# Cross attention of a two-layer decoder: keys on partitions, 256 queries moving, extra tokens as columns, layer 1 in one pass

## The chip, the cores and the metric

The kernel runs on the 8 cores of one Trainium2 chip, and no core waits for another. Each core has 64 of the 512 query positions of each of the 4 batches, 256 tokens in all, and reads the whole context. The metric is the device time in microseconds of the slowest core, as the median of several executions.

## The reference

Two pre-norm decoder layers run on `x` (4 x 512 x 256), each with self attention, cross attention over a context of 1601 keys of width 192, and a mixture of 8 experts. What changes here is the cross attention:

```
q = (x @ W_q) split into heads of 64        # 8 heads in layer 0, 16 in layer 1
k = context @ W_k ; v = context @ W_v
sim = q k^T * 64^-0.5                       # layer 0: masked keys get the lowest float
out = softmax(sim) v ; x += out @ W_o + b_o
```

Layer 0's mixture takes its gates from token 0 of each batch, so each core also carries these 4 extra tokens (`ALL` = 260) through layer 0.

## The kernel before

A head's keys are never formed. `cross_queries` multiplies each pair of heads' queries by W_k, so that scores are products of a query of width 192 with the raw context; likewise probabilities are first multiplied with the raw context (`values`), and the sums are turned and multiplied by W_v (`back`, `project`). Every operand of TensorE is split into a high and a low part in float32r (`TH`/`TL`, `NA`'s two halves, `QA`/`QL`/`QC`/`QD` against `A`/`BL`/`CM`/`DM`) for float32 accuracy.

`cross(layer, halves, ...)` does layer 0 in one pass and layer 1 in two, each over 8 heads (4 pairs): `cross_queries`, then `cross_blocks`, then `cross_output`. `cross_blocks` runs over blocks: one batch and one pair of heads, 128 queries on the partitions. Layer 0 has a fifth block per batch, with 8 rows: one extra token for each of 8 heads. So there are 20 blocks in layer 0 and 2 x 16 in layer 1.

A block: `scores` fills four banks of 402 keys with five matmuls each (L968; the first has 65 rows, mask included). VectorE's `least` reduces the banks to the row's extreme (L1109, L1144), ScalarE takes the exponential from the banks with that as bias and sums it (L1073, `PR`). TensorE turns `PR` in 13 tiles of 128 (L983), ScalarE lifts a group of four to `TH` (L1043), VectorE subtracts for `TL` (L1104). `values` multiplies the 13 tiles with `NA` (L997, 384 columns, L998, 192 columns). `UL` (L1082), `US` (L1151), `back` (L1005, L1006), `UT` (L1086, L1087, L1155, L1156), `project` (L1017) and the copies to `OT` (L1117, L1118) end it, one to two blocks later.

Each engine has its own queue, written out as a loop over blocks, and runs it strictly in order; semaphores join them. On TensorE a block's scores, the turns of the block before and its values alternate, so that two blocks are under way. The context of a batch comes in four loads of up to 804 KB (`load_context`) and is split in five parts, the high ones on ScalarE (`split_high`, L686 to L693) and the low ones on GpSimd (`split_low`, L702 to L714), while the batch before is at work; layer 1 does so twice. Between layer 1's passes stand `cross_output` (L1176 to L1198) and the second `cross_queries` (L798 to L871).

Elsewhere, self attention (L404 to L563) has an expert product spread through it: ScalarE, GpSimd (L367) and VectorE (L529) split weights there that lie in SBUF.

Of the kernel before, what the change touches and what calls it, by code (L numbers as in the profile page):

```python
# [12 lines left out]
P = 128  # L13
# [13 lines left out]
CH = 402  # L27
KP = 4 * CH
# [14 lines left out]
NH = (KT + 1) // 2  # L43


def rows_of(kt):
    return min(P, S2 - kt * P)


def raw(ap):  # L50
    return ap.bitcast(F32)


class Core:
# [540 lines left out]
    def cross(self, layer, halves, tiles, after=None, finish=None):  # L595

        extra = layer == 0  # L600
        with self.room() as sb:
            g = self.g = {}
            for n in ("A", "BL", "CM", "DM"):
                g[n] = sb(n, [P, 2, KP], F32R)
            g["NA"] = sb("NA", [P, 2, KT, 2 * CC], F32R)
            g["raw_in"] = sb("raw_in", [P, 2, KP])
            g["mask"] = sb("mask", [DH + 1, KP], U8)
            for n in ("QA", "QL", "QC", "QD"):
                g[n] = sb(n, [P, B, PAIRS, P], F32R)
                g[n + "0"] = sb(n + "0", [P, B, HG], F32R)  # L610
            g["WV"] = sb("WV", [P, 2, 2, HG * DH], F32R)
            g["OT"] = sb("OT", [P, PAIRS, ALL])
            g["WO"], g["BO"] = sb("WO", [P, PAIRS, C]), sb("BO", [P, C])
            W3 = [P, CK, (TT + 1) * P]
            HT = sb("HH", W3, F32R), sb("HL", W3, F32R)
            for half in range(halves):
                with self.room() as sb2:
                    WQR, WKR = sb2("WQR", [P, CK, HG * DH]), sb2("WKR", [P, PAIRS, C])

                    def ahead(sp):  # L620
                        self.load_queries(sp, layer, half, WQR, WKR)
                        if half == 0:
                            self.load_first(sp, layer)

                    if half == 0:
                        with self.room() as sb3:
                            self.norm(tiles, HT[0], sb3("Hn", [P, TT + 1, C]), ahead, HT[1])
                    else:
                        self.cross_output(layer, extra, ahead)
                    self.cross_queries(layer, half, HT, extra, WQR, WKR)  # L630
                last = half + 1 == halves
                self.cross_blocks(layer, extra, B if last else B + 1, after if last else None)
# [1030 lines left out]
```

## Time and profile before

| | |
|---|---|
| median of 3 runs | 1027.28 us (1026.48 to 1030.46) |
| span of the profiled execution, slowest core | 1025.1 us (cores 1010.3 to 1025.1) |
| TensorE matmul, weight load | 823.7 us (80%), 738.2 us (72%) |
| VectorE, ScalarE, GpSimd | 542.2 us (53%), 475.0 us (46%), 267.0 us (26%) |
| read from HBM | 69.34 MB, 72 GB/s |

The profiled execution's own time is known only by its span; the median lies 2.2 us above that. PE is TensorE's matmuls, PEld its weight loads, DVE VectorE, ACT ScalarE, POOL GpSimd. Matmul records overlap, as matmuls are pipelined, so the distance from start to start tells what one costs. PEclk is the granted clock as a share of 2.4 GHz.

### The profile page before, as it was taken

How to read it: one execution, taken by the hardware profiler on the slowest of the kernel's cores; microseconds unless marked ns; L12 is line 12 of the kernel's file. 1: busy time of each engine (PE TensorE's matmuls, PEld its weight loads, DVE VectorE, ACT ScalarE, POOL GpSimd, SP SyncE). 2: the span in 40 equal slices, each digit the busy share in tenths (PEclk: the TensorE clock that was granted, in tenths of full speed). 3: DMA queues.
4: the chain of work that ended last, by engine and by line, in shares of the span. 5: the costliest groups of instructions: out<-in, count | busy, mean ns of one | idle time of the engine just before them, and what ended most of it. 6: DMA issues, size and time to landing. Idle time of an engine off the chain costs nothing. (4 is left out here: it accounts for less than half of the span.)

```text
span 1025.1 us, 14095 instructions; the slowest of 8 cores (1010.3 to 1025.1 us)
## 1 busy us (share of the span) xinstructions
PE 823.7 (80%) x4962; PEld 738.2 (72%) x4962; DVE 542.2 (53%) x1307; ACT 475.0 (46%) x958; POOL 267.0 (26%) x157
## 2 busy tenths in 40 slices
PE   2677777895489999999645359999996699999967
PEld 2666666674388888888533359999995699999955
DVE  5558767753535454554356435454553555555544
ACT  3354444531655555534210356656553465565430
POOL 0835233320632323100030245224230043241000
PEclk9889888897679999999777569999997699999986
DMA  7022544321532111000030432122111321210220
GB/s 216 1 57 82 151 141 119 113 73 45 173 112 69 51 65 51 1 1 1 2 123 1 146 115 86 57 89 81 35 51 44 103 83 60 88 51 16 68 82 11
DMA packets 42575, 74.71 MB, mean 73 GB/s; under 512 B 3781, under 2 KB 31946, under 8 KB 42506
## 3 DMA queue, kind: packets, MB, share of 16 engines
q1 hardware_dynamic: 42506, 73.81, 23.0%
q8 instruction: 41, 0.67, 0.3%
q14 instruction: 28, 0.23, 0.1%
HBM read 69.34 MB, written 4.46 MB: 72 GB/s over the span
## 5 line engine op out<-in xcount | busy, mean ns | idle before, releaser
L997 PE MATMUL banks<-NA,TH 128*128 128x384 f32 (+2 forms) x676 | 201.9, 365 | 0.0
L1104 DVE TENSOR_TENSOR TL<-banks,TH 128x512 fp32r<-128x512 f32 (+1 forms) x208 | 114.9, 553 | 115.8 <-ACT TH L1043 115.6
L1043 ACT ACTIVATE TH<-banks 128x512 fp32r<-128x512 f32 (+1 forms) x208 | 101.5, 490 | 151.1 <-PE banks L983 150.5
L998 PE MATMUL banks<-NA,TL 128*128 128x192 f32 (+2 forms) x676 | 170.8, 253 | 0.0
L1073 ACT ACTIVATE PR<-banks,mneg 128x804 f32<-128x804 f32 (+1 forms) x104 | 95.9, 927 | 82.1 <-DVE mneg L1144 82.1
L997 PEld LDWEIGHTS banks<-NA,TH 128*128 128x128 f32 (+2 forms) x676 | 122.7, 182 | 6.8 <-issue 1.1
L998 PEld LDWEIGHTS banks<-NA,TL 128*128 128x128 f32 (+2 forms) x676 | 124.8, 185 | 0.2
L1109 DVE TENSOR_REDUCE mx<-banks 128x2 f32<-128x804 f32 (+1 forms) x104 | 102.4, 985 | 27.9 <-PE banks L968 27.7
L968 PE MATMUL banks<-DM,QD 65*128 65x402 f32 (+1 forms) x208 | 92.4, 444 | 23.4 <-PEq L97 16.4
L983 PE MATMUL banks<-ident,PR 128*128 128x128 f32 (+2 forms) x676 | 107.2, 272 | 3.3 <-DVE UT L1156 2.5
L983 PEld LDWEIGHTS banks<-ident,PR 128*128 128x128 f32 (+2 forms) x676 | 84.2, 142 | 15.6 <-issue 7.4
L1151 DVE SCALAR_TENSOR_TENSOR US<-banks,rec,UL 128x192 f32<-128x192 f32 (+1 forms) x52 | 21.7, 417 | 136.5 <-ACT UL L1082 136.5
L714 POOL TENSOR_TENSOR NA<-raw_in,NA 128x1344 fp32r<-128x1344 f32 (+1 forms) x20 | 57.7, 2883 | 118.9 <-ACT NA L693 118.9
L702 POOL TENSOR_TENSOR BL<-raw_in,A 128x1608 fp32r<-128x1608 f32 x10 | 36.2, 3622 | 180.0 <-ACT A L686 180.0
L968 PE MATMUL banks<-A,QA 128*128 128x402 f32 (+1 forms) x208 | 75.4, 362 | 0.0
L968 PE MATMUL banks<-A,QL 128*128 128x402 f32 (+1 forms) x208 | 74.8, 360 | 0.0
L968 PE MATMUL banks<-BL,QA 128*128 128x402 f32 (+1 forms) x208 | 74.5, 358 | 0.0
L968 PE MATMUL banks<-CM,QC 128*128 128x402 f32 (+1 forms) x208 | 74.4, 358 | 0.0
L438 PE MATMUL banks<-SS,FS 128*128 128x256 f32 x384 | 62.5, 320 | 14.5 <-DVE SS L529 14.5
L438 PEld LDWEIGHTS banks<-SS,FS 128*128 128x128 f32 x384 | 56.3, 222 | 16.5 <-issue 16.5
L1017 PE MATMUL banks<-UT,WV 64*128 64x128 f32 (+3 forms) x312 | 53.3, 291 | 17.9 <-DVE TL L1104 10.8
L1017 PEld LDWEIGHTS banks<-UT,WV 64*128 64x128 f32 (+1 forms) x312 | 43.9, 193 | 31.2 <-issue 19.9
(253 smaller groups left out, 1579.6 us busy)
## 6 DMA issues: line engine op xcount, KB each, us to landing
raw_in<-in_ctxA SPq DMA_DIRECT2D x12, 804.0 KB, 4.8
raw_in<-in_ctxC SPq DMA_DIRECT2D x12, 804.0 KB, 4.4
first<-in_w_in SPq DMA_DIRECT2D x16, 512.0 KB, 6.4
second<-in_w_out1T SPq DMA_DIRECT2D x16, 512.0 KB, 7.4
raw_in<-in_ctxN SPq DMA_DIRECT2D x12, 672.0 KB, 4.0
raw_in<-in_ctxN SPq DMA_DIRECT2D x12, 576.0 KB, 3.7
we<-wep SPq DMA_DIRECT2D x16, 256.0 KB, 8.0
NA<-we SPq DMA_DIRECT2D x16, 256.0 KB, 4.6
```

Source lines behind the costliest of these rows:

```text
L438: last = pe.matmul(J[:, m * C:(m + 1) * C], FS[:, h % 2, u, k, m * P:(m + 1) * P], SS[:, h % 2, v, k, :], start=(i == 0 and m == 0 and k = ...
L702: ins = pool.tensor_tensor(g["BL"][:, s, :], x[:, 0, :], raw(g["A"][:, s, :]), ALU.subtract)
L714: ins = pool.tensor_tensor(low, src, raw(high), ALU.subtract)
L968: last = pe.matmul(bank[c][0:r, 0:CH], x, k, start=(i == 0), stop=(i == len(parts) - 1))
L983: last = pe.transpose(J[0:k, o:o + r], PR[0:r, n % 2, t * P:t * P + k], ident[0:r, 0:r])
L997: pe.matmul(J[0:r, 0:2 * CC], TH[0:k, t * r:(t + 1) * r], NA[0:k, b % 2, t, :], start=(t == 0), stop=False)
L998: last = pe.matmul(J[0:r, 0:CC], TL[0:k, t * r:(t + 1) * r], NA[0:k, b % 2, t, 0:CC], start=False, stop=(t == KT - 1))
L1017: last = pe.matmul(J[:, i * r:(i + 1) * r], WV[0:rr, u, k, p * P:(p + 1) * P], U[0:rr, v, k, :], start=(m == 0), stop=(m == len(products) ...
L1043: act.activation(TH[0:k, t0 * r:t1 * r], TB[i % 2][0:k, 0:(t1 - t0) * r], ACT.Copy).then_inc(high, 1)
L1073: act.activation(PR[0:r, n % 2, 2 * hf * CH:2 * (hf + 1) * CH].rearrange("p (c k) -> p c k", c=2), SBK[0:r, 2 * hf:2 * hf + 2, 0:CH], ACT. ...
L1104: dve.tensor_tensor(TL[0:k, t0 * r:t1 * r], TB[i % 2][0:k, 0:(t1 - t0) * r], raw(TH[0:k, t0 * r:t1 * r]), ALU.subtract).then_inc(low, 1)
L1109: dve.tensor_reduce(mx[0:r, n % 2, 2 * hf:2 * hf + 2], SBK[0:r, 2 * hf:2 * hf + 2, 0:CH], AX.X, ALU.min).then_inc(mx_done, 1)
```

## The change

Scores are now formed with the keys on the partitions and the queries as the moving side: a unit is one batch and two pairs of heads, 256 columns, and in layer 0 the last unit of a batch has 16 further columns, the extra tokens for its 8 heads. A unit goes through 13 key tiles in 7 steps of two (the last has one). ScalarE copies the scores to SBUF (`evacuate`, into a ring `SX` of 10 steps; in layer 0 it adds the mask as bias, one instruction a tile), and VectorE keeps the running maximum over tiles (`most`). At the unit's end that maximum is turned by TensorE, reduced, and turned back as a value spread over all partitions (`most`, `spread` in `other`, `take`). From 8 steps later on VectorE subtracts it (`lessen`), ScalarE takes the exponential twice, once rounded to `TH` and once in full, VectorE forms `TL` (`lower`), and two steps after that `values` uses both. The turns of the probabilities are gone. The row's sum comes from a column of ones in `NA`.

Layer 1 runs in one pass over all 16 heads: its context is loaded and split once, and there is one `cross_output`, over 8 pairs. Context comes in chunks of two key tiles through rings of three (`RAWS`), each chunk one step of ScalarE and GpSimd. GpSimd also does the final scaling (`scale`). The second load of the expert weights (`after(sp, 1)`) moves from `cross_output` into `cross_blocks`, behind the first.

```diff
     def cross_blocks(self, layer, NP, extra, after=None):
+        NG = NP // 2
+        NU2 = B * NG
+        S = NCH * NU2
+        MR = 1 if extra else 2
...
+            at = NCH * u
+            misc += [(at + NCH, 0, "most", u, 0), (at + NCH, 1, "spread", u, 0), (at + NCH + VLAG, 1, "back", u, 0), (at + NCH + VLAG + 1, 0, "back", u, 1),
+                     (at + NCH + VLAG + 1, 1, "project", u, 0), (at + NCH + VLAG + 2, 0, "project", u, 1)]
...
+            keys_at = {NCH * (NG * (q // NCH) - 1) + q % NCH + 1: q for q in range(NCH, B * NCH)}
+            context_at = {k + VLAG: q for k, q in keys_at.items()}
...
             @block.gpsimd
             def _(pool):
+                def scale(u, j):
...
+                    pool.tensor_scalar(US[0:r, x, 0:CC], UR[0:r, x, :], rec[0:r, x:x + 1], None, ALU.mult)
+                    pool.tensor_scalar(US[0:r, x, CC:2 * P], UR[0:r, x, P:CC], rec[0:r, x:x + 1], None, ALU.mult).then_inc(us_ready, 1)
...
+                    if k in keys_at:
+                        q = keys_at[k]
+                        pool.wait_ge(k_high, q - NCH + 1)
+                        self.keys_low(pool, q, k_low, q - NCH)
+                    if k in context_at:
+                        q = context_at[k]
+                        pool.wait_ge(n_high, q - NCH + 1)
+                        self.context_low(pool, q, n_low)
...
             @block.tensor
             def _(pe):
+                def scores(k):
...
+                    if k >= 2:
+                        pe.wait_ge(evac_done, k - 1)
...
+                        for n, (keys, x) in enumerate(parts):
+                            last = pe.matmul(banks[0:m, 2 * (k % 2) + j, 0:width(u)], keys, Q[:, b, x, cols], start=(n == 0), stop=(n == len(parts) - 1))
...
+                for k in range(STEPS):
+                    if k < S:
+                        scores(k)
+                    if (k, 0) in at_step:
+                        other(*at_step[k, 0])
+                    if 0 <= k - VLAG < S:
+                        values(k - VLAG)
+                    if (k, 1) in at_step:
+                        other(*at_step[k, 1])
 
             @block.scalar
             def _(act):
...
+                def exponential(k):
...
+                    act.wait_ge(sub_done, k + 1)
+                    if k >= THR:
+                        act.wait_ge(v_ready, k - THR + 1)
+                    act.activation(TH[0:m, k % THR, 0:n, 0:w], SX[0:m, k % SRING, 0:n, 0:w], ACT.Exp).then_inc(exped, 1)
+                    act.activation(SX[0:m, k % SRING, 0:n, 0:w], SX[0:m, k % SRING, 0:n, 0:w], ACT.Exp).then_inc(exped, 1)
...
+                    if 0 <= k - SLAG < S:
+                        exponential(k - SLAG)
+                    if k < S:
+                        evacuate(k)
+                    if (k, 0) in at_step:
+                        turned(*at_step[k, 0])
+                    if k in keys_at:
...
+                        self.keys_high(act, q, k_high)
...
             @block.vector
             def _(dve):
...
+                def most(k):
...
+                    dve.wait_ge(evac_done, k + 1)
...
+                        ins = dve.tensor_tensor(MX[0:m, 0:n, 0:w], MX[0:m, 0:n, 0:w], SX[0:m, k % SRING, 0:n, 0:w], ALU.max)
...
+                def lessen(k):
...
+                    if i == 0:
+                        dve.wait_ge(misc_done, place["spread", u, 0] + 1)
+                    x = SX[0:m, k % SRING, 0:n, 0:w]
+                    dve.tensor_tensor(x, x, MB[0:m, 0:w].unsqueeze(1).to_broadcast([m, n, w]), ALU.subtract).then_inc(sub_done, 1)
 
+                def lower(k):
...
+                    dve.tensor_tensor(TL[0:m, k % TLR, 0:n, 0:w], SX[0:m, k % SRING, 0:n, 0:w], raw(TH[0:m, k % THR, 0:n, 0:w]), ALU.subtract).then_inc(tl_done, 1)
...
+                for k in range(STEPS):
+                    u, i = unit_of(k - VLAG - NCH)
+                    if i == 0 and 0 <= u < NU2:
+                        for j in range(blocks(u)):
...
+                            dve.reciprocal(rec[0:r, n % 3:n % 3 + 1], bank[4 + j][0:r, CC:CC + 1])
+                            dve.tensor_tensor(UR[0:r, n % 3, :], bank[4 + j][0:r, 0:CC], UL[0:r, n % 3, :], ALU.add).then_inc(u_added, 1)
+                    if (k - 1, 1) in at_step:
+                        take(*at_step[k - 1, 1])
+                    if 0 <= k - SLAG < S:
+                        lessen(k - SLAG)
+                    if 0 <= k - SLAG - 1 < S:
+                        lower(k - SLAG - 1)
+                    if k < S:
+                        most(k)
+                    if (k, 0) in at_step:
+                        take(*at_step[k, 0])
```

`SLAG` is 8, `VLAG` 10, `SRING` 10, `THR` 3, `TLR` 2, `NCH` 7. `keys_high` is one ScalarE copy of a chunk, 2 x 256 elements, and `keys_low` two GpSimd subtractions of 256; `context_high` and `context_low` are one instruction each, of 2 x 192. In `cross_queries` the queries of a pair go to one tile `Q` with four planes, for 8 pairs in layer 1, and the first batch's 7 key chunks and 7 context chunks are split between the jobs.

## Rows read from the trace of the kernel before

**Rows 1.** Stretches: busy us (instructions) of PE, PEld, DVE, ACT, POOL; PEclk, DMA, GB/s
```profile
60.00:245.00 185.00, 140.32 (x791) 119.56 (x789) 123.46 (x213) 81.54 (x144) 58.48 (x47) 0.86 0.34 105
283.10:501.90 218.80, 209.50 (x1340) 185.05 (x1340) 104.58 (x280) 108.45 (x236) 43.79 (x15) 0.96 0.13 41
572.20:603.30 31.10, 11.89 (x76) 10.84 (x76) 15.29 (x35) 17.64 (x33) 15.92 (x11) 0.61 0.52 162
603.30:784.80 181.50, 170.30 (x1072) 160.99 (x1072) 88.99 (x224) 102.08 (x197) 52.55 (x20) 0.96 0.21 65
784.80:810.10 25.30, 15.00 (x96) 14.20 (x96) 14.32 (x35) 11.63 (x32) 1.86 (x2) 0.70 0.28 84
810.10:989.40 179.30, 169.06 (x1072) 159.87 (x1072) 89.02 (x224) 94.68 (x191) 39.40 (x15) 0.97 0.19 62
```

**Rows 2.** The same view of one block of layer 1
```profile
955.21:965.59 10.38, 10.24 (x70) 9.71 (x68) 5.51 (x14) 4.74 (x11) 0.00 (x0) 1.00 0.01 2
```

**Rows 3.** TensorE in order of time, that block: start us, duration us, line
```profile
962.29 0.36 PE L997 MATMUL banks<-NA,TH 128*128 128x384 f32 x1
...
962.58 0.36 PE L997 MATMUL banks<-NA,TH 128*128 128x384 f32 x1
```

**Rows 4.** TensorE in order of time, query projections of layer 0, 260 columns
```profile
265.18 0.28 PE L798 MATMUL banks<-HL,WQ 128*128 128x260 f32 x1
265.30 0.40 PE L798 MATMUL banks<-HH,WQ 128*128 128x260 f32 x2
265.54 0.28 PE L798 MATMUL banks<-HL,WQ 128*128 128x260 f32 x1
```

**Rows 5.** VectorE in order of time, two SBUF tensors of 512 elements
```profile
595.80 0.67 DVE L870 TENSOR_TENSOR WV<-OT,WV 128x512 fp32r<-128x512 f32 x1
596.40 0.67 DVE L871 TENSOR_TENSOR WV<-OT,WV 64x512 fp32r<-64x512 f32 x1
```

**Rows 6.** ScalarE in order of time, 512 elements from SBUF
```profile
591.60 0.62 ACT L838 ACTIVATE WV<-OT 128x512 fp32r<-128x512 f32 x1
592.12 0.62 ACT L839 ACTIVATE WV<-OT 64x512 fp32r<-64x512 f32 x1
```

**Rows 7.** In order of time, all engines: VectorE hands over to ScalarE
```profile
756.90 0.16 DVE L1144 TENSOR_REDUCE mneg<-mx 128x1 f32<-128x4 f32 x1
...
757.09 0.93 ACT L1073 ACTIVATE PR<-banks,mneg 128x804 f32<-128x804 f32 x1 [1.15 <-DVE mneg L1144]
```

**Rows 8.** ScalarE's groups by form: count, busy us, mean ns, idle before
```profile
L1043 ACT ACTIVATE TH<-banks 128x512 fp32r<-128x512 f32 x144 | 85.8, 596 | 115.8 <-PE banks L983 115.7
...
L282 ACT ACTIVATE KH<-banks,bcol 128x512 fp32r<-128x512 f32 x8 | 5.5, 689 | 7.3 <-PE banks L262 7.3
```

**Rows 9.** In order of time, self attention: GpSimd and VectorE at once
```profile
116.61 2.53 POOL L367 TENSOR_TENSOR FS<-first,FS 128x1024 fp32r<-128x1024 f32 x1
116.85 3.36 DVE L529 TENSOR_TENSOR SS<-second,SS 128x1024 fp32r<-128x1024 f32 x1
```

**Rows 10.** Line L300's instructions: ns min/median/max, first and last start
```profile
L300 DVE TENSOR_TENSOR ql<-ql,qh x2: 428/632/835, 36.7 to 38.0; 128x260 f32<-128x260 f32 x2
```

**Rows 11.** VectorE's groups by form
```profile
L1151 DVE SCALAR_TENSOR_TENSOR US<-banks,rec,UL 128x192 f32<-128x192 f32 x48 | 20.0, 418 | 123.2 <-ACT UL L1082 123.2
L1155 DVE TENSOR_TENSOR UT<-banks,UT 128x128 fp32r<-128x128 f32 x48 | 13.4, 280 | 0.8 <-ACT UT L1087 0.8
...
L1117 DVE COPY OT<-banks 64x64 f32<-64x64 f32 x48 | 9.9, 207 | 7.0 <-PE banks L1017 7.0
...
L1131 DVE RECIPROCAL rec<-rec 128x1 f32<-128x1 f32 x48 | 7.9, 164 | 1.6
```

**Rows 12.** GpSimd's groups by form
```profile
L781 POOL TENSOR_TENSOR X<-X,BO 128x256 f32<-128x256 f32 x5 | 3.5, 725 | 0.2
```

**Rows 13.** GpSimd in order of time, beside the two instructions of rows 10
```profile
35.75 4.08 POOL L241 TENSOR_SCALAR alibi<-negj,slopecol 128x512 f32<-128x512 f32 x2
```

More of the change, by code:

```diff
@@ L593, in _, with cross @@
                     dve.tensor_tensor(X[0:n, t, :], bank[t][0:n, 0:C], X[0:n, t, :], ALU.add).then_inc(x_done, 1)
-    def cross(self, layer, halves, tiles, after=None, finish=None):
+    def cross(self, layer, tiles, after=None, finish=None):
         extra = layer == 0
+        NP = 4 if extra else 8
+        QW = NP * P + (2 * NP if extra else 0)
         with self.room() as sb:
             g = self.g = {}
[L603 to L632, printed above, removed]
-            self.cross_output(layer, extra, None if after is None else lambda sp: after(sp, 1))
@@ new lines, in cross, with ahead @@
+            with self.room() as sb2:
+                W3 = [P, CK, (TT + 1) * P]
+                HT = sb2("HH", W3, F32R), sb2("HL", W3, F32R)
+                WQR, WKR = sb2("WQR", [P, CK, NP * P]), sb2("WKR", [P, NP, C])
+                def ahead(sp):
+                    self.load_queries(sp, layer, WQR, WKR)
+                with self.room() as sb3:
+                    self.norm(tiles, HT[0], sb3("Hn", [P, TT + 1, C]), ahead, HT[1])
+                self.cross_queries(layer, NP, HT, extra, WQR, WKR)
@@ L720, in cross_queries @@
+    def cross_queries(self, layer, NP, HT, extra, WQR, WKR):
         nc, a, bank, X, g = self.nc, self.a, self.bank, self.X, self.g
@@ new lines, in turned @@
+                def turned(kind, u, j):
+                    if kind != "back":
+                        return
+                    i = place[kind, u, j]
+                    J = bank[7 - i % MR]
+                    r = rows(j)
+                    act.wait_ge(misc_ready, i + 1)
+                    if j < 2 and u >= 1:
+                        act.wait_ge(misc_ready, place["project", u - 1, j] + 1)
+                    T = UT[:, j, 0:2, :] if j < 2 else UT0[:, 0:2, u // NG * r:(u // NG + 1) * r]
+                    act.activation(T, J[:, 0:2 * P].rearrange("p (h q) -> p h q", h=2)[:, :, 0:r], ACT.Copy).then_inc(ut_high, 1)
@@ L1160, in cross_output @@
+    def cross_output(self, NP, extra):
         nc, bank, X, g = self.nc, self.bank, self.X, self.g
@@ L1557, in run @@
         W3 = [P, CK, (TT + 1) * P]
-        self.cross(0, 1, own)
+        self.cross(0, own)
         with self.room() as sb:
@@ L1585, in second_mixture @@
                     self.mixture1((HH, HL), parts(), wg, WG, scratch)
[L1587 removed]
+            self.cross(1, own[0:TT], load_experts, second_mixture)
 def layouts(i):
```

787 lines of the change are left out of this document (381 added, 406 removed).

## Prediction

> **What bounds the kernel now.** I read the stages first [rows 1]: cross attention's blocks take 218.8 us in layer 0 and 181.5 + 179.3 us in the two passes of layer 1, 580 of 1025 us, and the queries and output between the passes take 25.3. In the blocks TensorE is busy 94 to 96% of the time at a clock of 0.96 to 0.97 (full is 2.4 GHz). Then one block of 128 queries, from its first score matmul to that of the next [rows 2]: of 10.38 us TensorE works 10.24, VectorE 5.5, ScalarE 4.7. So TensorE is the bound. In its order by time a value pair (384 and 192 columns) comes every 0.29 [rows 3].
>
> **The change on TensorE.** A unit is two blocks wide (256 queries) and has 13 key tiles, walked in 7 steps of two. Scores: 13 x 5 = 65 matmuls of 256 columns. With 260 columns three took 0.36, so 0.12 each [rows 4]: 7.8 us. Values: 26 pairs of 0.29: 7.5. The 26 turns of probabilities go; 8 small turns and 10 projection products of about 0.1 to 0.12 stay or come: 2.0. Sum 17.3 us for what costs 2 x 10.38 = 20.8 now. In layer 0 every second unit has 16 extra columns (65 x 0.008 = 0.5) and a third value block (13 x 0.29 = 3.8), 21.5 in all, and the four small blocks of about 9 us go. By TensorE alone it is a gain.
>
> **The loop it adds.** Before, ScalarE and VectorE each read the score bank and TensorE's transposes lay between. Now each step is, in program order, on ScalarE: exp, exp (k-8), evacuate(k); on VectorE: lessen(k-8), lower(k-9), most(k). lessen feeds the two exps; evacuate is queued behind the exps; most waits for evacuate; the next lessen is queued behind most. That is a closed loop, of which only lower is outside (it runs under the exps). Prices: VectorE on two SBUF tensors of 512 elements takes 0.67, the next starts after 0.60 [rows 5]. ScalarE on 512 takes 0.62 from SBUF, the next after 0.52 [rows 6], 0.60 from PSUM [rows 8]; Exp, for which no row has this shape, I price as Copy. A hand-over costs 0.03 [rows 7], taken as 0.04. Loop: 0.67 + 0.04 + 0.52 + 0.52 + 0.60 + 0.04 + 0.60 (most, until lessen starts) = 2.99 us a step. TensorE needs 17.3/7 = 2.5. So it stops being the bound; it waits with its scores two steps ahead.
>
> A unit of layer 1, step by step. Five full steps: 14.95. Last step (one tile): evacuate 0.21 and most 0.27 shorter, the fold of MX 0.40 more: 2.91. Step 0: no most, but the maximum is turned: two transposes (0.6), the reduction; TensorE has put values(k-10) between (1.15), then two transposes (0.5) and the copy of MB (0.35) before lessen may start: 2.6. On VectorE inside the loop besides, in steps 3 to 5: two reciprocals and two sums of 192 (0.14 + 0.34 each, by the 0.16 and 0.42 of [rows 11] less the overlap): 0.96; two turned-back pairs at 0.28 less overlap, 0.40 each; two projections, two copies of about 0.21 each: 0.42: together 2.60. UL and UT on ScalarE (0.34, 0.38) fit while VectorE works. With 0.45 for `scale` (below): 23.5 us, against 20.8 now.
>
> Layer 0: evacuate is two instructions with a bias column. A bias costs 0.09 (0.689 against 0.596 [rows 8]): about 0.38 + 0.48 for 0.60, +0.26 a step, 1.4 a unit. The small products have one bank (MR = 1), so project(0) waits until VectorE has taken back(1), behind most: +0.9. Unit 25.8. The wide unit: 32 elements more in each instruction (0.15 a step, 0.9), a third reciprocal and sum 0.5, back(2) behind the third value block 1.1, reductions and scale 0.5: 28.8. A batch: 54.6, against 4 x 10.38 + 9.1 = 50.6 (the small block's 9.1 is an estimate, 218.8 less 16 x 10.38 and 16 for fill and end, over four).
>
> **GpSimd beside VectorE.** Before, every large VectorE operation of the blocks had a PSUM operand. Now most, lessen and lower read two SBUF tensors. What that costs with GpSimd at work is seen in self attention: L529 came at 116.85 while GpSimd's L367 ran from 116.61 to 119.14, and took 3.36 [rows 9]: to the end of L367, and 1.07 of its own. A key chunk is now two GpSimd instructions of 256 elements, 0.73 each [rows 12], started by keys_high just as most ends, and a context chunk one of 384 (by the same row 1.0), 0.1 before most ends, so ahead of lessen. Following the seven key steps and seven context steps of a batch change, and letting them hide under the PSUM operations of UR, back and project where those lie behind most, I get 3.3 + 3.7 = 7 us; three changes a layer, 21 each. Bounds: 0 (all hidden in VectorE's gap of 1.1 a step) and 7 x (1.46 + 1.0) = 17 a change. `scale` (tensor_scalar, four a unit) is less clear: a 260-element L300 took 0.43 and another 0.84 [rows 10], between 36.7 and 38.8, while GpSimd ran two tensor_scalars of 2.04 from 35.75 to 39.83 [rows 13]. I take 0.45 a unit, bounds 0 and 2.1.
>
> The Trainium skill (SBUF — State Buffer, section "SBUF: two separate sides") says that VectorE with two SBUF inputs and a GpSimd instruction that reads SBUF hold the shared ports exclusively for the whole instruction. L529 agrees; the short L300 doesn't. By the page alone the four scales of a unit would hold their full length.
>
> **Fill and drain.** The first 8 steps have no loop: 1.25 each in layer 1 (TensorE), 1.3 in layer 0: 10. After the last scores: spread 2.6, seven steps of lessen and lower at 1.25 to 1.3: 11.5; then last values, UR, back and project in a chain: 7.5 in layer 1, 15 in layer 0 (five small products in line, 20 products and eight copies of the extra tokens). The first of the units has no UR and back: -2.7.
> Layer 0: 10 + 3 x 54.6 + 28.8 - 2.7 + 11.7 + 15 = 227, with changes 248, for 218.8: **+29**.
> Layer 1: 10 + 15 x 23.5 - 2.7 + 11.4 + 7.5 = 379, with changes 400, for 181.5 + 25.3 + 179.3 = 386: **+14**.
> Queries of layer 1: 40 jobs for 20, at 0.33 a job, 14 chunks on ScalarE (7.8) in place of five large ones (7.1), the second half of WQ: +11 on 31.1. GpSimd's 7 x 1.46 + 7 x 1.0 ends with it. Layer 0, where GpSimd's 17 us and the BO sums are now last: +3. Output over eight pairs: +4. Loads cost nothing: 0.46 MB in each step of a change is 150 GB/s, no more than the 162 that the queries stage moved [rows 1], and three chunks are under way; if they came late, ScalarE would wait in keys_high and the exps queued behind it with it, and SyncE's one list of loads would hold back the context chunks behind a late key chunk. The expert weights, moved ahead to the last two batches, have over 150 us. WO is asked for one stage later and needed after it.
> Sum: 29 + 14 + 11 + 3 + 4 = **+61**. The profiled execution's span of 1025.1 becomes 1086; the median of the runs is 2.2 above that span, so **1088 us**.
>
> **Rivals.**
> *The locks hide.* GpSimd's work falls into VectorE's gaps: -42 - 10 = 1036. For it: the gap of 1.1 a step is as long as a context chunk. Against: the chunks are released by ScalarE right before lessen. Chance 0.11 (1032 to 1050).
> *Locks in full, or the clock sinks.* Full scales: 22 units x 1.65 = +36, 1124; that is also what the page's rule gives. The clock: with TensorE busy 76% the self-attention stage had 0.86 [rows 1], and new blocks have 17.3/23.5 = 74%. The mean need, 17.3/0.86 = 20.1, stays under 23.5, so I take 0; were nothing absorbed, 28% of 22 units at 34.6 for 23.5 would add 68. Chance 0.17 (1110 to 1150).
> *TensorE stays the bound, and it is faster.* If ScalarE and VectorE did overlap across steps so that a step took under 2.5 us, units would cost 17.3 and 21.5: layer 1 10 + 15 x 17.3 + 19 = 288, layer 0 10 + 3 x 38.8 + 21.5 + 27 = 175, and with the other stages' 18 the span is 1025 - 605 + 463 + 18 = 901, the time **903**. For it: busy sums are low, VectorE 15 and ScalarE 12 of 23.5. Against: both queues are strictly in order and each waits for the other in every step. It turns at a unit of 20.7 us (61/22 = 2.8 less than 23.5): below that the kernel is faster. All of the faster side: 0.15.
> *No change:* such losses and gains cancel, 0.07.
> That wide queries save TensorE time is not at risk: were a 256-column matmul 0.16, a unit would need 20 and still be under 23.5.
>
> **Numbers.** Forecast 1088 (1050 to 1110) 0.50, the rivals as above. A measurement of this kernel tells about 0.5%, 5 us, from no change. Slower 0.50 + 0.17 + 0.11 = 0.78, same 0.07, faster 0.15. The range leaves out most of the faster side and a few hundredths above: 1020 to 1135.
>
> **What would show it.** TensorE busy about 75% in the blocks, waiting for evacuate and lower; most waiting for evacuate, exp for lessen, at 3.0 us a step; lessen or lower with records over 1 us beside GpSimd's keys_low and context_low; units 23 to 24 us. Wrong would be: steps of 2.5 us with TensorE over 95% busy, no long VectorE records, or a clock well under 0.86.

## The result, and the profile after

The changed kernel takes **1124.9 us** (median of 4 runs, 1124.1 to 1126.1) against 1028.9 for the kernel before in the same runs: ratio **1.092**, 95% interval 1.087 to 1.097. Slower, as forecast, but by 96 us where the forecast was 61. The time lies in the outer range (1020 to 1135) and above the 1050 to 1110 that had the chance of 0.50: it falls where the prediction had put its second rival (1110 to 1150, chance 0.17). Some executions fall into a slower state with a lower clock; ratios and intervals leave them out, medians do not, which moves a median given below by at most 1.3 us.

The page of the changed kernel (line 1 gives the span; part 1 busy time, share and instructions; the rest are groups: busy us, mean ns, then idle time ahead of them and what ended it):

```profile
span 1123.0 us, 14756 instructions; the slowest of 8 cores (1108.0 to 1123.0 us)
...
PE 806.3 (72%) x4858; PEld 731.2 (65%) x4858; DVE 684.0 (61%) x1441; ACT 511.7 (46%) x1089; POOL 335.4 (30%) x366
...
L1001 PE MATMUL banks<-NA,TH 128*128 128x386 f32 (+2 forms) x676 | 238.9, 404 | 52.0 <-DVE UR L1191 45.6
...
L1068 ACT ACTIVATE TH<-SX 128x512 fp32r<-128x512 f32 (+3 forms) x168 | 101.6, 605 | 277.0 <-DVE SX L1143 273.4
...
L1130 DVE TENSOR_TENSOR MX<-MX,SX 128x512 f32<-128x512 f32 (+2 forms) x120 | 78.0, 650 | 119.1 <-ACT SX L1059 76.6
...
L1143 DVE TENSOR_TENSOR SX<-SX,MB 128x512 f32<-128x512 f32 (+3 forms) x168 | 130.7, 778 | 2.9
```

TensorE was busy 17 us less (823.7 on the page of before, 806.3 here) and fell to 72% of a longer span. VectorE's busy time rose from 542 to 684 us, and it is not full either (61%). No engine is the bound. The idle time says what is: ScalarE stood 273 us ahead of the first exp (`L1068`) waiting for lessen's result, VectorE 119 us ahead of most (`L1130`), which wants evacuate's result from ScalarE. The waits of the same kernel (us in all, times, longest):

```profile
ACT TH L1068 <- DVE SX L1143: 273.4, 162, 3.9
...
DVE MX L1130 <- ACT SX L1059: 76.6, 79, 1.1
...
DVE MX L1130 <- ACT SX L1056: 42.3, 39, 1.4
PE banks L1015 <- DVE MX L1135: 41.8, 21, 3.5
```

`L1059` and `L1056` are evacuate in layer 1 and layer 0. TensorE has two long waits of its own, for UR ahead of a unit's first values (45.6) and for the fold of MX ahead of the small transposes (41.8).

The stages after, in the columns of [rows 1]: blocks of layer 0, queries of layer 1, blocks of layer 1.

```profile
290.10:544.40 254.30, 196.46 (x1220) 179.01 (x1220) 149.81 (x308) 130.57 (x299) 88.20 (x103) 0.84 0.14 40
...
613.10:666.70 53.60, 24.04 (x148) 20.89 (x149) 25.59 (x56) 26.41 (x62) 23.64 (x27) 0.56 0.42 120
666.70:1085.60 418.90, 329.76 (x2160) 315.25 (x2160) 276.42 (x560) 210.83 (x443) 104.43 (x127) 0.88 0.12 36
```

In the blocks TensorE is busy 77% and 79% of the time (196.5/254.3, 329.8/418.9), where [rows 1] had 94 to 96%, and its clock is 0.84 and 0.88 for 0.96 and 0.97. The stages against those of before, with what the prediction gave each:

| stage | before | after | difference | forecast |
|---|---|---|---|---|
| up to the blocks of layer 0 | 283.1 | 290.1 | +7.0 | +3 |
| blocks of layer 0 | 218.8 | 254.3 | +35.5 | +29 |
| output of layer 0 and the stages between | 70.3 | 68.7 | -1.6 | (+4 with the last line) |
| queries of layer 1 | 31.1 | 53.6 | +22.5 | +11 |
| blocks of layer 1 (before: both passes and the stage between) | 386.1 | 418.9 | +32.8 | +14 |
| output of layer 1 and the end | 35.7 | 37.4 | +1.7 | |
| span | 1025.1 | 1123.0 | +97.9 | +61 |

One step of the blocks, in order of time (ScalarE and VectorE of the first unit of layer 1, which has no UR, back or project beside it):

```profile
689.86 0.69 DVE L1143 TENSOR_TENSOR SX<-SX,MB 128x512 f32<-128x512 f32 x1
...
690.58 0.63 ACT L1068 ACTIVATE TH<-SX 128x512 fp32r<-128x512 f32 x1 [1.36 <-DVE SX L1143]
691.12 0.62 ACT L1069 ACTIVATE SX<-SX 128x512 f32<-128x512 f32 x1
...
691.63 0.58 ACT L1059 ACTIVATE SX<-banks 128x512 f32<-128x512 f32 x1
...
692.25 0.69 DVE L1130 TENSOR_TENSOR MX<-MX,SX 128x512 f32<-128x512 f32 x1 [1.10 <-ACT SX L1059]
...
692.86 0.69 DVE L1143 TENSOR_TENSOR SX<-SX,MB 128x512 f32<-128x512 f32 x1
693.46 0.69 DVE L1151 TENSOR_TENSOR TL<-SX,TH 128x512 fp32r<-128x512 f32 x1
693.58 0.63 ACT L1068 ACTIVATE TH<-SX 128x512 fp32r<-128x512 f32 x1 [1.36 <-DVE SX L1143]
```

This is the loop that the prediction spelled out. Lessen starts at 689.86 in the step ahead and the exps begin 0.72 later (690.58, 691.12); evacuate is queued behind them (691.63); most waits 1.10 us for it (692.25); lessen is queued behind most (692.86); and the next exp is at 693.58, **3.00 us** after the last. Lower (693.46) runs under the exps. The prediction had 2.99, and no term of it is off by more than 0.02 (0.72, 0.54, 0.51, 0.62 and 0.61 us from start to start).

Taking the start of each `L1068` in ScalarE's order of time gives the length of every step. For the quickest unit of layer 1 without chunks beside it they are, from step 0 (the turned maximum): 2.8, 3.0, 3.8, 3.6, 4.2, 3.6, 2.7 = 23.8 us. The five units without chunks took 23.8 to 25.1, and nearly all of that spread is in step 0 (2.8 to 4.2).

### The profile page after: what moved, and what is told of

It is laid out like the page before. It is cut to its first block and busy times, and to the rows that moved or that the text cites. A ratio compares the mean times of both kernels' runs of the same rounds, so it can differ in the third digit from the quotient of the medians.

```text
span 1123.0 us, 14756 instructions; the slowest of 8 cores (1108.0 to 1123.0 us)
## 1 busy us (share of the span) xinstructions
PE 806.3 (72%) x4858; PEld 731.2 (65%) x4858; DVE 684.0 (61%) x1441; ACT 511.7 (46%) x1089; POOL 335.4 (30%) x366
## 5 line engine op out<-in xcount | busy, mean ns | idle before, releaser
L1001 PE MATMUL banks<-NA,TH 128*128 128x386 f32 (+2 forms) x676 | 238.9, 404 | 52.0 <-DVE UR L1191 45.6
L980 PE MATMUL banks<-Q,AC 128*128 128x256 f32 (+3 forms) x1248 | 240.9, 308 | 17.0 <-PEq L107 15.6
L1068 ACT ACTIVATE TH<-SX 128x512 fp32r<-128x512 f32 (+3 forms) x168 | 101.6, 605 | 277.0 <-DVE SX L1143 273.4
L980 PEld LDWEIGHTS banks<-Q,AC 128*128 128x128 f32 (+1 forms) x1248 | 198.3, 207 | 19.5 <-issue 16.1
L1002 PE MATMUL banks<-NA,TL 128*128 128x194 f32 (+2 forms) x676 | 184.0, 272 | 0.0
L1130 DVE TENSOR_TENSOR MX<-MX,SX 128x512 f32<-128x512 f32 (+2 forms) x120 | 78.0, 650 | 119.1 <-ACT SX L1059 76.6
L1143 DVE TENSOR_TENSOR SX<-SX,MB 128x512 f32<-128x512 f32 (+3 forms) x168 | 130.7, 778 | 2.9
L1151 DVE TENSOR_TENSOR TL<-SX,TH 128x512 fp32r<-128x512 f32 (+3 forms) x168 | 119.2, 710 | 4.0 <-PE banks L1002 3.4
L1069 ACT ACTIVATE SX<-SX 128x512 f32<-128x512 f32 (+3 forms) x168 | 98.6, 587 | 0.0
L980 PE MATMUL banks<-Q,BL 128*128 128x256 f32 (+3 forms) x312 | 93.9, 301 | 0.0
L1059 ACT ACTIVATE SX<-banks 128x512 f32<-128x512 f32 (+1 forms) x112 | 61.4, 549 | 9.5 <-PE banks L980 9.5
L1032 PE MATMUL banks<-UT,WV 128*128 128x128 f32 (+1 forms) x260 | 45.7, 317 | 17.9 <-DVE UT L1170 16.7
```

The source lines that it names most:

```text
L980: last = pe.matmul(banks[0:m, 2 * (k % 2) + j, 0:width(u)], keys, Q[:, b, x, cols], start=(n == 0), stop=(n == len(parts) - 1))
L1001: pe.matmul(J[0:r, 0:NW], TH[0:m, k % THR, j, q], NA[0:m, t, :], start=(t == 0), stop=False)
L1002: last = pe.matmul(J[0:r, 0:CC + 2], TL[0:m, k % TLR, j, q], NA[0:m, t, 0:CC + 2], start=False, stop=(t == KT - 1))
L1032: last = pe.matmul(J[:, x * n:(x + 1) * n], WV[:, v, h, cols], T[:, part, :], start=(m == 0), stop=(m == 4))
L1059: last = act.activation(SX[0:m, k % SRING, 0:n, 0:w], banks[0:m, 2 * (k % 2):2 * (k % 2) + n, 0:w], ACT.Copy)
L1068: act.activation(TH[0:m, k % THR, 0:n, 0:w], SX[0:m, k % SRING, 0:n, 0:w], ACT.Exp).then_inc(exped, 1)
```

## The experiments

Three questions stood open: is it the loop (and not VectorE's load, the rings or GpSimd) that costs the time, where are the 35 us by which the sum fell short, and is the design itself slower or only its order? The first four kernels go to the first, the others to the rest. Three of them (e2_one_exp, e3_lower_twice, e4_no_low) ran once each. The kernel before ran beside each group: 1029.6 us beside the e kernels, 1031.8 beside g_scale, f2_queries_max and f3_all, 1031.0 beside f4_most_later and f6_without_lag, 1029.7 beside h1_halves. So two or three us between kernels of different groups say nothing.

### The order of two calls on ScalarE

```diff
+                    if k < S:
+                        evacuate(k)
                     if 0 <= k - SLAG < S:
                         exponential(k - SLAG)
-                    if k < S:
-                        evacuate(k)
```

> The only edit is the order of two calls on ScalarE: it evacuates the score banks of step k before it takes the two exps of step k-8. Theory (the closed loop lessen, exp, exp, evacuate, most sets 3.00 us a step): with the order turned, evacuate no longer waits for lessen, the loop is open, and a step takes what the busiest engine needs: TensorE 17.3 us a unit of layer 1, about 20.5 in layer 0, with hand-overs some 18.5 and 21. Blocks of layer 1 419 -> about 312 us, of layer 0 254 -> about 200, the time 1125 -> about 965, and TensorE's granted clock in the blocks back at 0.95. Rival 1 (GpSimd's locks and the chain of turned maximum, UR, back and project set the unit, the loop only fills the time between): the plain steps of 3.00 shrink to about 2.1 but the others stay, 1040 to 1090. Rival 2 (ring sizes or the two pairs of score banks set the step): 1110 to 1130.

Measured: **1031.5 us**, ratio 1.0025 (1.0003 to 1.0047) to the kernel before. Two calls in the other order took 93 us away. From its page:

```profile
PE 754.6 (73%) x4858; PEld 681.6 (66%) x4858; DVE 680.0 (66%) x1441; ACT 515.1 (50%) x1089; POOL 335.1 (33%) x366
...
L1068 ACT ACTIVATE TH<-SX 128x512 fp32r<-128x512 f32 (+3 forms) x168 | 100.8, 600 | 58.7 <-DVE SX L1143 53.2
```

ScalarE's wait for lessen fell from 273 to 53 us. Plain steps (those without UR, back, project or chunks) fell from 3.00 to 2.35, which is TensorE's own pace: in such a step (670.53 to 672.89) it is never idle. The stages (blocks of layer 0, of layer 1, and 80 us inside the latter):

```profile
290.00:516.80 226.80, 179.96 (x1220) 162.98 (x1220) 150.76 (x308) 130.71 (x299) 89.17 (x103) 0.91 0.17 44
639.80:989.10 349.30, 302.17 (x2160) 289.88 (x2160) 270.43 (x560) 214.55 (x443) 104.55 (x127) 0.95 0.14 43
880.00:960.00 80.00, 70.67 (x530) 67.75 (x530) 65.57 (x140) 50.88 (x108) 21.77 (x27) 1.00 0.23 63
```

From 880 to 960 us, in which four units pass, TensorE has 70.7 us of work at the full clock: 17.7 a unit, for the 17.3 of the prediction. Against the 386.1 of before, layer 1's blocks now take 349.3. So the loop is shown, and it was the whole reason for which the wide queries were slower in layer 1.

My number, 965, was 66 us too low, and 1031.5 lies nearer to the first rival's 1040. What speaks against that rival is the steps: it left those with UR, back and project as they were, and they fell too, from 3.8, 3.6, 4.2 and 3.6 us to 3.0, 3.2, 3.4 and 2.4. The 66 us are in two places: layer 1's blocks took 349 for 312 (units without chunks 18.9 to 19.7 for 18.5, but those with chunks 20.3 to 24.9), layer 0's 227 for 200 (units 23.5 to 28.3 for 21).

### One term of the loop taken out

```diff
-                    act.activation(SX[...], SX[...], ACT.Exp).then_inc(exped, 1)
...
-                    dve.wait_ge(exped, 2 * k + 2)
+                    dve.wait_ge(exped, k + 1)
...
-                    dve.tensor_tensor(TL[...], SX[...], raw(TH[...]), ALU.subtract)
+                    dve.tensor_tensor(TL[...], raw(TH[...]), raw(TH[...]), ALU.subtract)
```

> Leaves out the second exp of each step (the full-precision copy from which lower takes the low part; lower subtracts the high part from itself, so the low parts of the probabilities are zero and the values are less precise). Order of the calls as in the changed kernel. Theory (closed loop): one of its five terms, 0.52 us, goes, so plain steps fall from 3.00 to 2.48 and 168 steps give 168 x 0.52 = -87 us, a little less where TensorE's 2.5 a step or the misc steps of 4.2 take over: 1125 -> 1040 to 1055. Rival (ScalarE has 54% idle, its busy time is not what is waited for): under 20 us.

Measured: **1052.9 us**. Plain steps are 2.47 to 2.48 us in layer 1, 3.00 less 0.52 (2.75 for 3.27 in layer 0). ScalarE had 54% idle time, and still 0.52 us of its work in each step was worth 72 us in all. As expected by the loop (1040 to 1055); the rival, under 20 us, falls.

### Work outside the loop doubled

```diff
+                    dve.tensor_tensor(TL[...], SX[...], raw(TH[...]), ALU.subtract).then_inc(again, 1)
+                    dve.wait_ge(again, k + 1)
                     dve.tensor_tensor(TL[...], SX[...], raw(TH[...]), ALU.subtract).then_inc(tl_done, 1)
```

> Does lower (the 128x512 subtraction on VectorE that gives the low part of the probabilities) twice in every step, with the same result: 168 x 0.6 to 0.7 = 112 us more work on VectorE, busy share 61% -> 70%. Theory (lower is the one large operation outside the closed loop and sits in VectorE's wait of 1.1 us for evacuate): plain steps stay at 3.00, a few us more in all where steps carry UR, back and project or a GpSimd lock: 1125 -> 1125 to 1145. Rival (VectorE's total work sets the step): +112, about 1235.

Measured: **1145.4 us**, +20 for 116 us more of VectorE's time (its page: 800 us busy). One plain step of it:

```profile
698.70 0.68 DVE L1151 TENSOR_TENSOR TL<-SX,TH 128x512 fp32r<-128x512 f32 x1
...
699.42 0.69 DVE L1153 TENSOR_TENSOR TL<-SX,TH 128x512 fp32r<-128x512 f32 x1
...
700.49 0.69 DVE L1130 TENSOR_TENSOR MX<-MX,SX 128x512 f32<-128x512 f32 x1 [0.38 <-ACT SX L1059]
```

The second lower lies in the gap ahead of most, whose wait goes from 1.10 to 0.38, and the step stays 3.00. The 20 us are in the steps 0 (3.4 to 4.1; in the changed kernel 2.8 to 4.2, most of them near 3), where lower runs ahead of the reduction and copy of the turned maximum, and beside chunks. So of two operations of the same size on two engines one is worth 0.52 us a plain step and the other nothing: what counts is whether it lies in the loop.

### GpSimd's chunk work left out

```diff
                         pool.wait_ge(k_high, q - NCH + 1)
-                        self.keys_low(pool, q, k_low, q - NCH)
+                        pool.memset(tick[:, q:q + 1], 0.0).then_inc(k_low, 2)
```

(and the same for the context chunk; batches 1 to 3 then work with stale low parts)

> Leaves out the low parts of the key and context chunks of batches 1 to 3 (GpSimd's subtractions in the blocks; it only signals with a one-element fill, so these batches use stale low parts). ScalarE's high parts, the loads and scale stay. Theory (the shared port, and the chunks that it holds up, cost what my sum put at 21 us a layer; from the unit times of the changed kernel, 25.5 and 29 us for units with chunks against 24.6 without, I now read some 13 in layer 1 and 12 in layer 0): 1125 -> 1095 to 1105. Rival (the locks are taken up by VectorE's waits): 1120 to 1125. Rival (in full, every chunk costs its whole GpSimd time): 1070.

Measured: **1093.9 us**, -31, just below the 1095 to 1105 expected. Layer 1's blocks took 397.1 for 418.9, **-22**; layer 0's 244.9 for 254.3, **-9**. In layer 1 all units from the third to the fifteenth are now 23.8 to 24.2 us. One mechanism is seen in the changed kernel, beside a product of `scale` and beside a context chunk, in order of time:

```profile
708.74 0.77 POOL L948 TENSOR_SCALAR US<-UR,rec 128x192 f32<-128x192 f32 x1 [43.27 <-DVE UR L1191]
...
708.88 0.82 DVE L1143 TENSOR_TENSOR SX<-SX,MB 128x512 f32<-128x512 f32 x1
...
782.82 1.03 POOL L683 TENSOR_TENSOR NA<-RN,NA 128x384 fp32r<-128x384 f32 x1 [2.71 <-ACT NA L677]
...
782.96 1.43 DVE L1143 TENSOR_TENSOR SX<-SX,MB 128x512 f32<-128x512 f32 x1
```

Lessen, started 0.14 us into the chunk's subtraction, took 1.43 for 0.69: to the end of GpSimd's instruction (783.85) and 0.54 of its own. Started 0.14 us into a product of `scale`, it took 0.82, not the 1.17 to which the same sum comes (0.63 to the end, and 0.54). It is GpSimd's products that are drawn out when VectorE is at work: the one at 787.56, started 0.09 us behind a lessen, took 1.74 for 0.76. GpSimd's subtractions are drawn out in that order too (1.07 for 0.73 at 731.13).

The 22 us are not the price of this alone. VectorE is busy 16.7 us less in layer 1's blocks (259.8 for 276.4), of which 10.5 are lessen's, the one that lies in the loop. And the fifteen steps 0 came to 44.5 us together for 51.2: locks in them, and TensorE's waits and clock, went at once, and this kernel does not take them apart.

The Trainium skill (SBUF — State Buffer, section "SBUF: two separate sides") says that the ports VectorE and GpSimd share are held exclusively for a whole instruction by the one that starts first. For the subtractions of two tensors the trace agrees (1.43). For the product by a column it does not where GpSimd starts first, and the measurement decides: VectorE's instructions of this size took 0.68 to 0.85 beside `scale` alone in the changed kernel.

### `scale` from GpSimd to ScalarE

What was left between 1031 and the 965 expected? In the kernel with the order turned, a unit with key chunks, in order of time:

```profile
778.67 0.72 POOL L668 TENSOR_TENSOR BL<-RA,AC 128x256 fp32r<-128x256 f32 x1 [0.38 <-ACT AC L661]
...
779.48 0.73 POOL L670 TENSOR_TENSOR AC<-RA,AC 64x256 fp32r<-64x256 f32 x1
...
780.31 1.60 POOL L948 TENSOR_SCALAR US<-UR,rec 128x192 f32<-128x192 f32 x1
...
782.39 0.76 POOL L948 TENSOR_SCALAR US<-UR,rec 128x192 f32<-128x192 f32 x1
...
782.56 0.66 PE L1025 MATMUL banks<-ident,US 128*128 128x128 f32 x2 [1.77 <-POOL US L949]
...
786.06 0.57 PE L1001 MATMUL banks<-NA,TH 128*128 128x386 f32 x1
```

`scale` stands in GpSimd's queue behind the chunk's two subtractions, TensorE waits 1.77 us for it, and its next value matmuls come at 0.57 for 0.36.

```diff
-                    pool.tensor_scalar(US[...], UR[...], rec[...], None, ALU.mult)
+                    act.activation(US[...], UR[...], ACT.Copy, scale=rec[...])      # behind evacuate(k)
```

> On top of the turned order (e1_swap): scale (the four small products US <- UR, rec of each unit) leaves GpSimd and runs on ScalarE behind evacuate. In e1_swap the units with chunks take 24.5 to 28.2 us against 19.3 to 24 without, and in them TensorE waited 1.8 to 3.0 us for US, which stood in GpSimd's queue behind two or three chunk subtractions; after each such wait its matmuls came at 0.57 for 0.36 us for some 4 us. Theory (that queue, not the port alone, is what is left of GpSimd's cost): units with chunks lose 3 to 4 us, five of them in all, and 4 more under 1 us each at the two units behind them, the others 0.3 to 0.5: 1031 -> 1000 to 1012. Rival (ScalarE's 1.3 us more a unit delay the exps and so the values as much as is won): 1025 to 1040. Rival (the port: scale itself was what locked VectorE): more than 35 us won, under 996.

Measured: **1018.3 us** (expected 1000 to 1012), ratio **0.987** (0.984 to 0.990): 1.3% under the kernel before, a small gain but beyond the interval. The blocks:

```profile
293.70:515.80 222.10, 178.58 (x1220) 162.94 (x1220) 147.86 (x308) 140.98 (x339) 56.34 (x63) 0.92 0.17 45
640.40:976.60 336.20, 293.63 (x2160) 282.76 (x2160) 265.90 (x560) 229.87 (x507) 56.95 (x63) 0.98 0.15 45
```

Layer 1: 336.2 for 349.3; the units with key chunks went from 24.5 to 24.9 down to 21.9 to 22.2. Layer 0: only 222.1 for 226.8. Its longest units, the third and the fifth by their exps, stayed at 28 us: beside them run both the third value block of the wide unit ahead and key chunks. The seventh, with a third block beside it and no key chunks, took 23.6, so some 4.5 us go with the chunks: its long step is 5.0 us, theirs 6.7, in which ScalarE waits 4.01 us for TensorE's scores (at 371.40). So the gain was about half of what I expected. What holds the 5.0 us step, the single bank for the small products or the third block, no run here takes apart.

### Layer 1's queries, and one step more for the turned maximum

```diff
-SLAG, VLAG = 8, 10
-SRING, THR, TLR = 10, 3, 2
+SLAG, VLAG = 9, 11
+SRING, THR, TLR = 11, 3, 2
...
-            jobs += [(kind, p, h) for kind in ("a", "c") for h in range(2)]
-            jobs += [("q", p + PAIRS, 0)] if p + PAIRS < NP else []
+            jobs += [("a", p, h) for h in range(2)]
+            jobs += [("q", p - 1 + PAIRS, 0)] if p and p - 1 + PAIRS < NP else []
+            jobs += [("c", p, h) for h in range(2)]
```

(MB gets two buffers, `u % 2`; the loads of the first chunks move from the norm's list to that of the queries stage)

> On top of the turned order (e1_swap), two edits in different stages. Queries: the first three key and context chunks are loaded behind the stage's start, not ahead of it, and the product of query p+4 comes one product group later. Blocks: lessen lags by 9 steps in place of 8 with two buffers for the turned maximum, so the turned maximum of a unit has one step more. Theory: layer 1's queries stage began 5.9 us late because SyncE's list of loads held the stage boundary, and TensorE waited 2.24 us for VectorE in each of four groups: -6 and -9. Step 0 of a unit took 3.15 for 2.35 us: -0.8 x 22 = -17, and +5 for one step more of fill and drain a layer. 1031 -> about 1004. Rival (the loads then come late and hold ScalarE in the queries stage): the stage shrinks by under 5. Rival (step 0 is TensorE's own small transposes, 0.8 us, which stay): nothing in the blocks, 1016 or more.

Measured: **1037.0 us**, ratio 1.0056 (1.0030 to 1.0081), where about 1004 was expected: no gain on the order alone (1.0025). Two misses.

The lag: step 0 did fall from 3.15 to 2.35, but step 6 rose from 1.87 to 3.30, and layer 1's blocks from 349.3 to 356.6. It is the same place in time under another number. When TensorE has turned the maximum, the scores behind it are late, evacuate waits for them (1.96 us at 689.36 with the order alone, 1.66 at 691.43 here), and the exps are queued behind evacuate: with a lag of 8 they are those of step 0, with 9 those of step 6. The other waits of TensorE, first with the order alone and then here:

```profile
PE banks L1015 <- DVE MX L1135: 13.0, 20, 1.8
...
PE banks L1024 <- DVE m L1166: 12.8, 20, 1.3
...
PE banks L1019 <- DVE MX L1139: 2.8, 4, 1.6
```

TensorE's wait for the fold of MX is nearly gone (13.0 to 2.8 us). The wait for the reduction of the turned maximum has come in its place (3.6 to 12.8): on VectorE it now stands behind lessen and lower (687.90, 688.51, and the reduction at 689.22).

The queries: from the end of the norm to the first block 43.2 for 49.5, -6 and not -15.

> All edits together: the turned order on ScalarE, the queries stage, the longer lag of lessen with two buffers, and scale on ScalarE. If the gains are of different waits they add up: 1031 - 25 - 27 = 975 to 985, which beats the kernel before (1029) by 4 to 5%. Rival (they share one wait, TensorE's in the first steps of a unit): about 1000.

Measured: **1023.2 us** (ratio 0.993, 0.988 to 0.998): better than f2_queries_max by 14, as `scale` was worth before, and worse than `scale` alone by 5. The gains don't add up because one of them is a loss.

### The loss of the longer lag, from both sides

```diff
-            misc += [(at + NCH, 0, "most", u, 0), (at + NCH, 1, "spread", u, 0), ...
+            misc += [(at + NCH, 1, "most", u, 0), (at + NCH + 1, 0, "spread", u, 0), ...
```

> On top of f3_all: in TensorE's order the transposes of the maximum (most) come behind the values of their step, not ahead, and the transposes back (spread) ahead of the values of the next step; the lag of 9 and the two buffers stay. In f3_all step 0 of a unit came down from 3.15 to 2.35 us but the step before it rose from 1.9 to 3.3, so the longer lag lost 0.7 a unit. Theory (TensorE, strictly in order, waits in its own queue for VectorE's fold of MX, whatever lessen's lag): behind 1.2 us of values the fold is done, the step falls to about 2.0, units of layer 1 from 20.0 to 18.7; 22 x 1.2 = -26 us and fewer matmuls at the half rate: 1023 -> 992 to 1000. Rival (the step before is long for another reason, as lower's or evacuate's lag): within 5 us of 1023.

Measured: **1015.3 us** (ratio 0.984, 0.981 to 0.987), 8 us better than f3_all, where I expected 26. Step 6 fell from 3.3 to 2.5, but step 0 rose from 2.35 to 2.55. A unit went from 20.0 to 19.4. My reason, the wait for the fold, was the small one: over the whole kernel TensorE's waits for the reduction fell from 9.8 to 2.9 us and those for the fold from 2.8 to 1.0.

The other way, with lag and buffers as in the changed kernel again:

> f3_all without the longer lag and the second buffer of the maximum: the turned order, the queries stage and scale on ScalarE. If the lag is what took f2_queries_max up, this is g_scale (1018) less the 6 us that the queries stages of f2_queries_max and f3_all show: 1010 to 1014. Rival (run to run scatter of the chips hides it): 1018 to 1023.

Measured: **1011.1 us**, ratio **0.9815** (0.978 to 0.985), inside the 1010 to 1014 expected: with the next kernel, h1_halves, the best of the versions, 1.9% under the kernel before and 10% under the changed one. Queries stage 43.3, blocks 222.4 and 336.2, as in the two runs that it combines.

### Why the queries stage starts late

ScalarE and GpSimd of the changed kernel around the norm's end (SyncE's list is marked `SPq`):

```profile
613.85 0.38 SPq L640 DMA_DIRECT2D WQR<-in_L1q  x1
...
614.60 0.38 SPq L641 DMA_DIRECT2D WKR<-in_L1kT  x1
...
624.30 3.51 POOL L737 MEMSET Q<- 64x4096 f32 x1 [41.42 <-POOLq L107]
...
626.63 1.06 ACT L795 ACTIVATE WQ<-WQR 128x1024 fp32r<-128x1024 f32 x1 [8.70 <-DMA WKR<-in_L1kT]
```

I had blamed SyncE's list, whose chunk loads hold the start of the stage back to 624.3. With the chunk loads out of it (f6_without_lag) GpSimd's fill started right behind the norm, but ScalarE still waited 6.6 us for WKR (5.5 to 8.3 in the four kernels without them, 8.5 to 9.7 in the six with them). What is left above the 3.8 us of the kernel before goes with the size: the kernel asks for both halves of WQ and WK at once, 1024 KB each, and the second lands 12.0 us after its issue.

```diff
-        sp.dma_start(WQR[:, :, :], a[ws + "q"].rearrange(...)).then_inc(self.wq_in, 16)
-        sp.dma_start(WKR[:, :, :], a[ws + "kT"].rearrange(...)).then_inc(self.wq_in, 16)
+        for h in range(WKR.shape[1] // PAIRS):
+            n = slice(h * PAIRS * P, (h + 1) * PAIRS * P)
+            sp.dma_start(WQR[:, :, n], a[ws + "q"][:, n].rearrange(...)).then_inc((self.wq_in, self.first_in)[h], 16)
+            ...
```

> On top of f6_without_lag: layer 1's query weights are loaded, copied and split in two halves of 512 KB (the second half of WQ and WK behind the first, and used by the second four query pairs). The kernel before loaded such halves once per pass; the changed kernel asks for 1024 KB + 1024 KB at once, and WK landed 12.0 us after its issue (10.0 and 11.6 in f6_without_lag and f4_most_later, where the chunk loads are behind the stage's start), while SyncE's list was long free. Theory (the size of the weight load, not SyncE's list, delays the stage): ScalarE waits 4 us for WKR in place of 6.6 to 8.7, WK's copy and its low part take 1.0 and 1.2 us in place of 1.9 and 2.3 before the first products: -4 to -6 us in the stage, 1011 -> 1005 to 1008. Rival (the stage's 14 chunk jobs on ScalarE refill the gap): within 2 us.

```profile
591.20 0.38 SPq L643 DMA_DIRECT2D WKR<-in_L1kT  x1
...
598.60 1.06 ACT L800 ACTIVATE WQ<-WQR 128x1024 fp32r<-128x1024 f32 x1 [4.08 <-DMA WKR<-in_L1kT]
```

ScalarE's wait fell to 4.08 us and the first query product came 6.9 us behind the norm's last transpose, for 9.4. But the time was **1012.8 us** (ratio 0.982, 0.979 to 0.986) where 1005 to 1008 was expected, no better: from the first product to the first block it then took 35.6 us for 33.9. The size of the load as a cause of the late start is shown, by one trace against four; that the late start costs anything is not. What paces the stage behind it stays open; ScalarE's 14 chunk copies between the jobs are a guess.

## Why the prediction was right, and where its sum was off

**TensorE gets cheaper and stops being the bound: right.** 17.3 us a unit; 17.7 where it can be read (e1_swap, full clock). Busy 77 and 79% in the blocks, forecast about 75.

**The closed loop, 2.99 us a step: right to 0.01**, and shown from three sides: the order turned (-93 us), a term inside taken out (3.00 to 2.48), an operation outside doubled (3.00 stays). Pricing Exp as Copy at 0.52 was right.

**The unit of layer 1: 23.5 forecast, 23.8 to 25.1 measured** without chunks. In the one of 23.8: full steps 3.00 for 2.99; the last step 2.70 for 2.91; step 0 2.8 for 2.6; UR, back, project and `scale` together 3.27 (the excess of steps 2 to 5 over 3.00: 0.79, 0.63, 1.24, 0.61) for 3.05.

**GpSimd: 7 us a batch change.** Layer 1: 22 us for three, by the run without the low parts; forecast 21. That they agree is in part luck, as the 22 hold more than the locks (lessen, in the loop, is longer by 10.5 us). Layer 0: 9 for 21, over-estimated. `scale` cost VectorE up to 0.2 us an instruction, less than the 0.45 a unit that I took. What I had not priced is that it waits in GpSimd's own queue behind the chunks. TensorE waits for it 21.8 us in all in the changed kernel, where no run shows what that costs; with the loop open it costs 13 us (g_scale).

**Drain: the largest term mis-sized.** I gave 11.4 us in layer 1 and 11.7 in layer 0 from the last unit's spread to its last exp: the spread at 2.6 and seven steps at 1.25 to 1.3. They took 19.4 and 22.0, **+18** in all. Behind the last scores the UR, back and project of the unit before still run in the steps, and steps 2 to 4 took 3.0 to 5.1 us as if nothing had ended. I had counted them in every unit but this. Another 3.6 us are in the spread itself (4.2 and 4.6 for 2.6).

**Fill and tail:** fills 12.7 (layer 1) and 13.0 (layer 0) for 10 each (+6), tails 9.9 and 20.5 for 7.5 and 15 (+8). Most of what the fill of layer 1 is over is TensorE's clock. The engine comes from a wait of 5.1 us (at 666.71), and its first scores run at the lower of its two levels, 1.2 GHz. The stretch at the start of layer 1's blocks, and the one behind it:

```profile
666.70:672.00 5.30, 5.29 (x25) 5.30 (x26) 0.02 (x1) 1.19 (x2) 0.00 (x0) 0.50 0.81 246
672.50:678.50 6.00, 5.90 (x50) 5.64 (x48) 3.37 (x7) 2.76 (x5) 0.00 (x0) 1.00 0.16 58
```

The first steps took 2.1, 2.1 and 1.7 us (evacuate at 669.22, 671.35, 673.05), the later ones 1.2 (674.24, 675.42): some 2.4 of the 2.7 us. ScalarE's table load ahead of the first exp (1.28 us) costs nothing here: the exp still waits 0.93 us behind it for lessen.

**Clock taken at no cost: not quite.** It is 0.84 and 0.88 in the blocks, close to the 0.86 that I had read from [rows 1], and plain steps don't feel it. But the fill does, as just shown, and in step 0 TensorE is inside the chain of the turned maximum. Two steps 0 of layer 1 after equal waits for the fold of MX, 2.34 and 2.33 us: in one the matmuls behind came at full rate and the step took 2.80; the other was

```profile
1006.98 0.66 PE L1015 MATMUL banks<-ident,MX 128*128 128x128 f32 x2 [2.34 <-DVE MX L1135]
...
1007.92 0.57 PE L1001 MATMUL banks<-NA,TH 128*128 128x386 f32 x1
...
1010.65 0.69 DVE L1143 TENSOR_TENSOR SX<-SX,MB 128x512 f32<-128x512 f32 x1
```

with values at 0.57 for 0.36, and took 4.17. The granted clock behind the two waits:

```profile
1007.00:1010.40 3.40, 3.40 (x15) 3.40 (x16) 1.40 (x4) 1.21 (x3) 0.00 (x0) 0.52 0.02 5
1032.00:1034.00 2.00, 1.88 (x15) 1.85 (x16) 1.38 (x4) 1.21 (x3) 0.00 (x0) 1.00 0.00 0
```

Four of the fifteen steps 0 took over 4 us.

**Queries of layer 1: +22.5 for +11.** Two steps missed. "Loads cost nothing" looked at the chunks alone and not at the weights, whose halves became one load twice as long: ScalarE's wait for it is 8.7 us for 3.8 before. And 40 jobs at 0.33 was TensorE's cost, while it waits 1.5 to 3.0 us for VectorE ahead of each of the four later query products. Layer 0's queries: +7 for +3, there ScalarE did wait for chunk loads (2.4 and 2.9 us at most), the very stall that I had named for the blocks and costed at nothing here.

The 37 us missed on the span: blocks of layer 1 +19 (drain 8, units 6, fill 3, tail 2), blocks of layer 0 +6 (drain 10, tail 5, fill 3, less 12 in the units, by as much as the locks were put too high), queries +15, and -4 of output that didn't come. The rival at 1124 gave the right time by the wrong ways: neither full scales nor a clock that sinks the mean. That the time lies inside the outer range is owed to that rival's share of it, and so is luck in part.

## What to carry to other kernels

Where two in-order engines hand work to each other in both directions within a step, follow the queue order around: if the path closes, its length and not any busy share is the step's time, and one call moved ahead of another can be worth more than an operation left out (93 us against 72 here). Price the last round of a pipeline with all that is left over from the round before it. A change that joins two passes also joins their loads: ask when the first byte that is needed lands.

## What was not expected of the hardware

- With TensorE behind a wait of 1.8 to 2.3 us, the matmuls that follow come at half the rate (0.57 for 0.36 us, of 386 columns; granted clock 0.50 to 0.52) for some 3 to 7 us, sometimes; a wait of the same length 25 us later left them at full rate. No run shows what decides. Where TensorE isn't in the chain this costs nothing; in f3_all it made one step of two units 5.0 us, where the same step of another unit, behind an equal wait (2.07 us at 700.66), took 3.15 at full rate:

```profile
784.82 1.25 PE L1021 MATMUL banks<-UT,WV 128*128 128x128 f32 x5 [2.08 <-DVE UT L1173]
...
786.45 0.57 PE L990 MATMUL banks<-NA,TH 128*128 128x386 f32 x1
```

- A GpSimd subtraction of two tensors that starts first holds VectorE to its end (1.43 us for 0.69); a GpSimd product by a column that starts first doesn't (0.82), and both can themselves be held up by VectorE (1.07 for 0.73, 1.74 and 1.60 for 0.76).
- The loop's period repeats to 0.01 us over the plain steps of layer 1: 3.00, and 2.48 with one exp less.
